# Writing out the loops over halves and batch pairs of an attention and mixture-of-experts kernel, and moving its zero fill to the sync engine's queue

## The diff under test

The loops over halves, over pairs of batches, and two short loops of the sync engine are written out as Python loops, so that `half` and `i` are constants in the program instead of registers. The tile `zeros` is called `filler`. The seven fills leave ScalarE's program; the sync engine issues one behind each mask load of batches 1 to 7 of the first half, and waits once for `filler` to be set. ZFILLS stays 7 (BH is 8).

```diff
-    ZFILLS = 7
+    ZFILLS = BH - 1
@@ sync
-            with sp.Fori(0, HALVES) as half:
+            for half in range(HALVES):
...
                     load_mask(half * BH + i + 1)
-
-                with sp.Fori(0, BH - 1) as i:
+                    if half == 0:
+                        sp.dma_start(rows_z[:, i:i + 1, :, :].rearrange("p i a t -> p (i a) t"),
+                                     filler[:, :].unsqueeze(1).to_broadcast([P, ZTILES * T // P, P])).then_inc(zero_in, 16)
+
+                sp.wait_ge(zero_z, 1)
+                for i in range(BH - 1):
                     moves(i)
...
-                with sp.Fori(0, 2) as i:
+                for i in range(2):
@@ gpsimd, tensor, scalar, vector (each)
-            with pe.Fori(0, HALVES) as half:
+            for half in range(HALVES):
...
-                with pe.Fori(0, BPAIRS - 1) as i:
+                for i in range(BPAIRS - 1):
@@ scalar
-            act.wait_ge(zero_z, 1)
-            for i in range(ZFILLS):
-                act.dma_start(rows_z[:, i:i + 1, :, :].rearrange("p i a t -> p (i a) t"),
-                              zeros[:, :].unsqueeze(1).to_broadcast([P, ZTILES * T // P, P])).then_inc(zero_in, 16)
```

More of the change, by code:

```diff
@@ L129, in adaln_ffn @@
             ctxT = sb(att, "ctxT", [P, DC, T])
-            zeros = sb(att, "zeros", [P, P])
+            filler = sb(att, "filler", [P, P])
         with ExitStack() as ffn:
@@ L350, in _ @@
                                     base=0, pattern=[[-1, P]], channel_multiplier=1).then_inc(ident_ok, 1)
-            nc.gpsimd.memset(zeros[:, :], 0.0).then_inc(zero_z, 1)
-            with pool.Fori(0, HALVES) as half:
+            nc.gpsimd.memset(filler[:, :], 0.0).then_inc(zero_z, 1)
+            for half in range(HALVES):
                 def mask_of(b):
@@ L404, in _ @@
                 bias_of(half * BH, False)
-                with pool.Fori(0, BPAIRS - 1) as i:
+                for i in range(BPAIRS - 1):
                     for j in range(2):
@@ L898, in hidden_high @@
                 nc.scalar.activation(h_hi[:, l % 2, c, :], hid[:, i % 2, :], ACT.Copy).then_inc(hhi_ok, 1)
-            act.wait_ge(zero_z, 1)
-            for i in range(ZFILLS):
-                act.dma_start(rows_z[:, i:i + 1, :, :].rearrange("p i a t -> p (i a) t"),
-                              zeros[:, :].unsqueeze(1).to_broadcast([P, ZTILES * T // P, P])).then_inc(zero_in, 16)
-            with act.Fori(0, HALVES) as half:
+            for half in range(HALVES):
                 def step_of(i, s, behind, ahead_, main=True):
@@ L942, in _ @@
                     step_of(0, s, False, True)
-                with act.Fori(0, BPAIRS - 1) as i:
+                for i in range(BPAIRS - 1):
                     for s in range(GPB, PG):
@@ L1128, in accumulate @@
                                                    ALU.mult, ALU.add).then_inc(acc_ok, 1)
-            with dve.Fori(0, HALVES) as half:
+            for half in range(HALVES):
                 def step_of(i, s, behind, main=True):
@@ L1155, in _ @@
                     step_of(0, s, False)
-                with dve.Fori(0, BPAIRS - 1) as i:
+                for i in range(BPAIRS - 1):
                     for s in range(GPB, PG):
```

## The program it belongs to

```python
q = xt @ Wq.T                                  # xt: x with its last two axes swapped, 8 heads of 32
logits = (scores * cmask + (1.0 - cmask) * NEG) * rmask   # scores: scaled q q^T of each head
attn = softmax(logits)
out = merge_heads(attn @ qh) @ Wo.T
...
probs = softmax(x @ W_router.T)
rw, sel = top_k(probs, 2)
shared_out = (silu_and_mul(x @ Ws_gate_up) @ Ws_down) * sigmoid(x @ W_sgate.T)
sparse_out = sum over e of combine[:, e] * (silu_and_mul(x @ We_gate_up[e]) @ We_down[e])
x = x + shared_out + sparse_out
```

## Where the time went without the edit

| what | value |
|---|---|
| device time, median of 3 (lowest to highest) | 2105.3 us (2102.43 to 2108.15) |
| the profiled execution: time, span | 2107.8 us, 2106.2 us |
| PE, DVE, ACT, POOL busy | 93%, 53%, 44%, 17% |
| chain that ended last | PE 82%, issue 6%, ACT 4%, DVE 4%, ACTq 2% |
| zero fills, from issue to landing | 7 of 1792 KB, median 15.5 us |
| instruction queues q8, q14 | 100 packets, 1.64 MB; 97 packets, 0.79 MB |

### Profiler output for the unedited kernel

One profiled execution on the slowest core, in us unless ns is written; L12 is line 12 of the kernel. 1 busy time (PEld: TensorE's weight loads), 2 busy tenths in 40 slices (PEclk: granted clock), 3 DMA queues, 4 the chain that ended last, 5 costly groups with the idle time before them and its releaser, 6 DMA issues.

```text
span 2106.2 us, 41068 instructions
## 1 busy us (share of the span) xinstructions
PE 1954.1 (93%) x12780; PEld 1530.1 (73%) x12781; DVE 1117.4 (53%) x2302; ACT 927.1 (44%) x2036; POOL 366.6 (17%) x459
## 2 busy tenths in 40 slices
PE   1799999899998999999969999998999899999998
PEld 0465656588887998888746665666888798988876
DVE  0577778643334445634538777785333335464354
ACT  0787878631212334421129888885222123343110
POOL 0322222032000001102222222210600000011121
PEclk6899999999999999999989999999999999999999
DMA  9200000123002334512240000002401034353123
GB/s 283 68 7 8 12 8 2 50 113 117 15 28 96 116 116 162 191 50 71 87 154 12 7 8 8 7 2 76 175 28 42 29 102 147 127 193 120 42 70 130
DMA packets 87991, 162.16 MB, mean 77 GB/s; under 512 B 6649, under 2 KB 38393, under 8 KB 87794
## 3 DMA queue, kind: packets, MB, share of 16 engines
q1 hardware_dynamic: 41954, 75.17, 10.7%
q0 software_dynamic: 20640, 71.71, 10.2%
q10 hardware_dynamic: 25200, 12.85, 2.2%
HBM read 102.55 MB, written 57.15 MB: 76 GB/s over the span
## 4 chain that ended last, share of the span: by engine, by line
PE 82%; issue 6%; ACT 4%; DVE 4%; ACTq 2%; DMA 1%; DVEq 1%; POOL 0%; SPq 0%; POOLq 0%
PE bank L544 8%; PE bank L595 8%; PE bank L597 8%; PE bank L596 7%; PE bank L531 5%; PE bank L757 5%; PE bank L759 4%; PE bank L758 4%; PE bank L561 4%; PE bank L612 4%; PE bank L614 4%; PE bank L613 4%; PE bank L507 3%; PE bank L776 2%; PE bank L778 2%
## 5 line engine op out<-in xcount | busy, mean ns | idle before, releaser
L1062 DVE CUSTOM_DVE_ANT_0 lneg<-bank,bias 128x512 f32<-128x512 f32 x512 | 325.4, 685 | 142.1 <-PE bank L531 130.3
L856 ACT ACTIVATE probs<-lneg,nmax 128x512 f32<-128x512 f32 x512 | 364.8, 719 | 59.8 <-PE bank L544 38.3
L544 PEld LDWEIGHTS bank<-ident,probs 128*128 128x128 f32 x2048 | 223.3, 142 | 103.5 <-issue 75.7
L544 PE MATMUL bank<-ident,probs 128*128 128x128 f32 x2048 | 284.3, 282 | 1.6 <-DVE pT L1070 1.4
L595 PE MATMUL bank<-xt_hi,gu_hi 128*128 128x512 f32 x704 | 277.8, 395 | 0.0
L597 PE MATMUL bank<-xt_hi,gu_lo 128*128 128x512 f32 x704 | 276.3, 392 | 0.0
L596 PE MATMUL bank<-xt_lo,gu_hi 128*128 128x512 f32 x704 | 273.8, 389 | 0.0
L892 ACT ACTIVATE hid<-bank 128x512 f32<-128x512 f32 x88 | 52.7, 599 | 499.3 <-PE bank L597 483.9
L1110 DVE TENSOR_TENSOR hid<-bank,hid 128x512 f32<-128x512 f32 x88 | 60.9, 692 | 322.1 <-PE bank L597 306.0
L757 PE MATMUL bank<-gu_hi,xe_hi 128*128 128x352 f32 x584 | 195.3, 334 | 18.9 <-issue 16.1
L1070 DVE COPY pT<-bank 128x512 f32<-128x512 f32 x256 | 164.6, 685 | 59.4 <-PE bank L544 59.4
(11 more groups left out here) (161 smaller groups left out, 3213.3 us busy)
## 6 DMA issues: line engine op xcount, KB each, us to landing
raw_gu<-in_L_ffn_We_gate_up POOLq DMA_DIRECT2D x28, 704.0 KB, 6.0
xin<-rows SPq DMA_DIRECT2D x75, 256.0 KB, 2.6
rows<-ye SPq DMA_DIRECT2D x73, 256.0 KB, 2.0
rows<-zeros ACTq DMA_DIRECT2D x7, 1792.0 KB, 15.5
acc<-in_x SPq DMA_DIRECT2D x9, 1024.0 KB, 9.5
out<-acc SPq DMA_DIRECT2D x8, 1024.0 KB, 4.3
raw_dn<-in_L_ffn_We_down POOLq DMA_DIRECT2D x14, 512.0 KB, 4.4
raw_gu<-in_L_ffn_Ws_gate_up SPq DMA_DIRECT2D x8, 768.0 KB, 5.4
```

The costliest lines, as they stand in the source:

```text
L544: last = nc.tensor.transpose(T_BANK[r % 2][:, k * P:(k + 1) * P], probs[:, r, k * P:(k + 1) * P], ident[:, :])
L856: nc.scalar.activation(probs[:, r, :], lneg[:, r, :], ACT.Exp, bias=nmax[:, n:n + 1], scale=-1.0, accum_out=rsum[:, n:n + 1]).then_inc(e_d ...
L1062: nc.vector.tensor_tensor_reduce(out=lneg[:, r, :], in0=S_BANK[r][:, :], in1=bias[:, s % TC, :], scale=-1.0, scalar=BIG, op0=ALU.add, op1= ...
```

## Expected

The prediction took ScalarE's queue to set the pace where the change acts first. It summed 39 + 14 + 4 + 18 = 75 us, so 2105 - 75 = 2030 us, with a range of 2003 to 2060 us.

## On the chip

The kernel now needs 3.0% less time.

| | before | after |
|---|---|---|
| device time, median (lowest to highest) | 2106.73 us (2102.43 to 2108.49), 4 runs | 2041.83 us (2041.58 to 2042.21), 4 runs |
| profiled execution: time, span | 2107.8 us, 2106.2 us | 2041.69 us, 2040.1 us |
| ratio, 95% interval | | 0.9695 [0.9678, 0.9712] |
| sequencer and engine records in the trace | 41068 | 37054 |

The page after, the lines that answer to those of before: 40 slices of 51 us, the instruction queues (packets, MB, share), and the fills (issues, KB each, us to landing).

What follows compares the result with a forecast made beforehand.

Steps and rivals of the forecast that it cites:

- The main cause: At the head, ScalarE's seven fills delay its qT copy and TensorE stands still 40.33 us; moving them takes 39 us off.
- The fills in the attention: Fills moved into the attention, where the DMA engines are 6% busy rather than 93%, were charged nothing.
- The pair loop's jumps: Two jumps back in each half's attention, at about 3.5 us each with the recovery, make 14 us to gain.
- The half's jump: Writing out the loop over halves removes the jump between them, for perhaps 4 us.
- Constants for registers: In the attention, registers behind most waits go; of 43 us of "issue", 9 us per half come back, 18 in all.
- The other side: Seven fills each hold up code fetches about 6 us, costing 42 us; with slower second-half fetching, about 2115 us; slower: 0.03.

## Afterwards

### Why the prediction was right, and which terms were mis-sized

The forecast was 2030 us in a range of 2003 to 2060 us; the measured time is 2041.83 us, 64.9 us less than before where 75 us were forecast. The main step held; the step that failed is the last term of the sum, the gain from constants in the place of registers.

**The main cause: the fills left ScalarE's program (forecast 39 us, measured 38.2 us).** The step was that ScalarE issues seven zero fills ahead of its first copy, that TensorE stands still for that copy, and that the wait goes when the fills go. With the fill moved alone and the loops kept, the kernel took 2067.97 us, 38.2 us under the kernel before, and its first scores came 38.1 us earlier. It is the program order and not the load on the DMA engines: with all seven fills issued at once on the sync engine's queue, the DMA engines stayed full from 16 to 24 us and the first scores still came at 24.4 us. One row was misread, at no cost to the sum: 16.27 us is where the first projection ends, not the second, which starts only behind the wait, at 56.59 us.

**The fills in the attention (forecast 0, measured 0).** With a fill behind each mask load of the first half, its batches take 41.4 to 41.6 us, those of the second half without fills the same. This rests on the pacing of one fill per batch: issued at once ahead of the second mask they held that mask back and gave 24.2 us away again (2066.03 us).

**The pair loop's jumps (forecast 14 us, measured 16).** The prediction took 3.5 us for each of the four jumps, TensorE's pause and the slower matmuls behind it. Each jump lengthened two batches by 3.6 to 4.4 us together; the four of them make 16.3 us. The pause goes with a fetch of code. At all ten jumps at which TensorE paused (four each before the change and with the fill moved alone, two with only the halves written out), instruction queue q8 carried a packet within 0.3 us of the pause's start and one 0.4 us behind its end. With only the halves written out, q8 was silent through the first half's two jumps; TensorE did not pause, and each cost 1.8 us, behind VectorE's own wait of 2.5 us. The experts' loops are short, some 89 records of TensorE a round, weight loads and sequencer included, against 1757; at their jumps at 666.2 and 672.9 us in the kernel before, TensorE did not wait and q8 was silent. That q8 is TensorE's queue, and that the packet is what it waited for, is inferred from this. The Trainium skill says in Runtime: NRT & Kernel Launch, section Instruction fetch mechanics, that a taken branch whose target is outside the engine's current window forces a DMA fetch before execution goes on; the packets and pauses at the ten jumps agree.

The lower clock is a smaller part. Behind three of the four pauses before the change the granted clock is 0.50, the 1.2 GHz level, for 3.4 us, and eight transposes take 1.90 instead of 1.02 us; TensorE had stood idle for 2.62 to 2.91 us. Behind the fourth, of 2.57 us, it stayed at 1.00 (1307.9 to 1311.3 us), and that jump cost 3.6 us. The queue over the first pause of the kernel before (186.5 to 191 us), and the window behind that pause (clock third from the end):

```profile
q8 instruction: 2, 0.03, 2.7%
```

```profile
190.36:193.77 3.41, 3.41 (x28) 2.19 (x24) 2.08 (x8) 1.14 (x3) 0.94 (x3) 0.50 0.04 12
```

**The half's jump (forecast 4 us, measured 0.9 us at the boundary, but 3.3 us at the head).** The prediction gave the jump between the halves perhaps 4 us. At the boundary TensorE's pause lay beside a longer path, the load of the next mask, which takes 6.6 us before the change and 6.8 us after it, so little came back. At the head a gain came that the prediction had not: as a loop, the half's body began with a load of ScalarE's function table ahead of the first copy (1.28 us), and TensorE's next projection took 3.69 instead of 1.98 us. With the fill moved alone the first scores came at 27.7 us, with the loops written out too at 24.4 us. That the two together come to 4.2 us, close to the forecast, is luck.

**Constants for registers (forecast 18 us, measured about 5): the term that failed.** The prediction took 9 of the 43 us of "issue" in each half as register work that would go, and counted all of it as time. The two attentions gained 21.5 us, of which the jumps are 16.3 us, so some 5 us are left; the batches without a jump agree, 41.9 us before and about 41.5 us after. The "issue" did go, but the time did not go with it. In the first attention's chain "issue" is 43 us before (12.6% of 340 us), 38 us with the pair loop written out and the half still in a register (10.8% of 351 us), and 28 us with both written out (8.3% of 340 us). So the last step took 10 us of "issue" away, as much as forecast; yet it shortened the two attentions by only 1.7 and 0.9 us. In its place ScalarE's exponentials (`probs`) hold 33 us of the chain (9.8%) where they held 24 us (6.9%). The step that failed is thus to take a share of the chain for time that comes back, without asking which engine is ready only just before: here it was ScalarE. The term was 13 us too large. The jumps were 2 us better than forecast, and 2 us more came from the parts behind the attentions, which the forecast did not have; these offsets, which are luck, bring the miss in the gain down to 10 us.

**The other side** (fills that hold code fetches up, some 2115 us) did not show: the batches with and without fills are alike, and the loops written out alone took 2080.1 us, 26.1 us less than before. The 2115 us was not added up either: its 42 us on 2030 us make 2072 us, and the rest has no figure. The two parts of the change add up, 38.2 + 26.1 = 64.3 us. The instruction queues carry less after the change, 86 and 58 packets instead of 100 and 97.

Left open: why the first half's loop ran two rounds without fetching code when only the halves were written out, while the second half's did not (its place in the code had moved, but no run varied that alone); why the clock stayed up behind some pauses (in the kernel with the fill moved alone behind one of 2.71 us); and differences of up to 3 us between kernels in the part of a half behind its attention.

### What to carry to other kernels

A DMA that was issued in an engine's program while the queue was full held that engine for 5.4 to 7.1 us, so large fills belong on an engine with nothing due, and there one at a time, between the loads that are due: moving them gained 38.2 us, and a burst on the new engine gave 24.2 us of the change away again. All engines that jump at the same place have to be written out together: with TensorE written out alone the jumps still cost 7.9 of 16.3 us, as VectorE paused at its own. Before counting "issue" as a gain, split it into the pauses at jumps, which show as single pieces of over 2 us, and the rest; for the rest, look which engine stands just behind: 10 us of it left the chain of one attention and 1.7 us of time came back.

### What the runs showed of the hardware

- ScalarE's last six fills took 42.54 us to issue: 12.1 us for the first of them, then 5.5 to 6.4 us each while the queue was full (1792 KB, in packets of about 512 bytes: 12.85 MB in 25200 packets). On an empty queue one was issued in 0.54 us and landed in 8.7 us (median).
- A jump back of a loop of 1757 TensorE records a round, weight loads and sequencer included, came with 2.57 to 2.91 us without work at each of ten jumps where the instruction queue q8 carried packets, and with none at the two where q8 was silent. In that silent case q8 carried nothing from 139 to 320 us, so two whole rounds of the loop ran without a packet. Jumps of the experts' loops, some 89 records a round, came without a pause and without packets (664 to 675 us in the kernel before).
- Behind three of four such pauses in the kernel before the granted clock fell to 0.50 for 3.4 us, and these jumps cost 4.1 to 4.4 us; behind the fourth it stayed at 1.00, and the jump cost 3.6 us. At the two jumps without a pause of TensorE it did not fall.
- ScalarE's table load took 1.28 us in every kernel, and where the half was a loop, one stood ahead of the first copy in each half. With the halves written out, the first half's was gone, and the second half's stood ahead of its first exponential (at 1037.93 us after the change), where ScalarE had not been idle in front of it. The Trainium skill gives the same load in ScalarE: Activation LUTs, section What ACT_TABLE_LOAD costs, as about 1283 ns; the profile's mean is 1283 ns.
